# Layer 2 of a fused attention pair with a mixture of experts: q and k projected transposed and kept in fp32, rotation moved to VectorE, orders within units rewritten

**Trace summary.** The page is one execution under the profiler, slowest core; times in us unless marked ns, Lnnn a source line. Parts: engine busy times, 40 slices in busy tenths (PEclk is TensorE's granted clock), DMA queues, the critical chain, the costliest instruction groups (busy, mean ns, idle before and its releaser), DMA issues.

```text
span 1525.9 us, 32446 instructions
## 1 busy us (share of the span) xinstructions
PE 1454.5 (95%) x9056; PEld 1267.6 (83%) x9056; DVE 1267.1 (83%) x3263; ACT 879.4 (58%) x2329; POOL 594.2 (39%) x634
## 2 busy tenths in 40 slices
PE   5999999999999999998899999999999999998886
PEld 4888888888888887887778888888888888887785
DVE  6787667766777669999989999999999999998788
ACT  4666566656666556555455555555555555556864
POOL 3343333233333335555533333333333335453454
PEclk9999999999999999999999999999999999999998
DMA  4121111111121121212111122112111212110011
GB/s 138 63 74 64 69 62 55 55 69 69 48 69 55 69 87 58 96 69 76 63 55 69 69 83 69 63 54 83 69 62 62 82 69 70 48 55 29 1 35 62
DMA packets 57585, 98.96 MB, mean 65 GB/s; under 512 B 6864, under 2 KB 13264, under 8 KB 57552
## 3 DMA queue, kind: packets, MB, share of 16 engines
q1 hardware_dynamic: 57408, 98.51, 18.5%
q10 hardware_dynamic: 144, 0.07, 0.0%
HBM read 28.30 MB, written 4.19 MB: 21 GB/s over the span
## 4 chain that ended last, share of the span: by engine, by line
PE 59%; DVE 22%; issue 10%; ACT 5%; POOL 2%; DMA 1%; DVEq 0%; ACTq 0%; SPq 0%; POOLq 0%
PE ps_proj L1545 22%; PE ps_y L1620 10%; PE ps_s L1580 6%; PE ps_tr L1562 6%; PE ps_o L1607 5%; PE ps_tr L1594 4%; PE ps_o L1609 4%; DVE probs L983 4%; DVE rot_b L953 3%; DVE probs L972 3%; DVE scratch L943 2%; DVE qkT_low L919 2%; DVE qk L961 2%; ACT qkT_high L572 1%; DVE xn L901 1%
## 5 line engine op out<-in xcount | busy, mean ns | idle before, releaser
L414 POOL TENSOR_TENSOR rot_a<-scratch,rope_sb 128x512 f32<-128x512 f32 x128 | 183.9, 1439 | 246.8 <-DVE scratch L943 126.2
L1545 PE MATMUL ps_proj<-w_high,xq_high 128*128 (+1 forms) x504 | 212.9, 422 | 0.2 <-ACT v L611 0.2
L1545 PE MATMUL ps_proj<-w_high,xq_low 128*128 (+1 forms) x504 | 199.3, 396 | 0.0
L1545 PE MATMUL ps_proj<-w_low,xq_high 128*128 (+1 forms) x504 | 198.0, 393 | 0.0
L983 DVE TENSOR_SCALAR probs<-probs,inv_sum 128x256 f32<-128x256 f32 (+1 forms) x512 | 174.0, 382 | 9.1
L403 POOL TENSOR_TENSOR meansq<-sumsq,eps_sum 128x4 f32<-128x4 f32 x128 | 28.2, 220 | 380.7 <-DVE sumsq L924 380.7
L1620 PE MATMUL ps_y<-w_high,oT_high 128*128 (+1 forms) x512 | 157.8, 308 | 9.9 <-DVE oT_low L995 7.7
L1580 PE MATMUL ps_s<-qkT_high 128*128 128x256 f32 (+1 forms) x512 | 160.3, 313 | 5.3 <-DVE qkT_low L919 2.7
L1607 PE MATMUL ps_o<-probsT,v 128*128 128x256 f32 x512 | 154.5, 383 | 1.0 <-ACT probsT L586 0.6
L1562 PE MATMUL ps_tr<-ident_sb,qk 128*128 128x128 f32 x1024 | 144.9, 275 | 8.7 <-DVE qk L1301 5.0
L1594 PE MATMUL ps_tr<-ident_sb,probs 128*128 128x128 f32 x896 | 139.6, 276 | 10.3 <-DVE probs L983 8.1
(11 more groups left out here) (190 smaller groups left out, 4050.2 us busy)
## 6 DMA issues: line engine op xcount, KB each, us to landing
w_stage<-in_weights SPq DMA_DIRECT2D x64, 256.0 KB, 2.7
xq_high<-xT_high SPq DMA_DIRECT2D x63, 256.0 KB, 2.3
xq_low<-xT_low SPq DMA_DIRECT2D x63, 256.0 KB, 2.4
xv_high<-xT_high SPq DMA_DIRECT2D x63, 256.0 KB, 2.3
xv_low<-xT_low SPq DMA_DIRECT2D x63, 256.0 KB, 2.4
res<-in_x SPq DMA_DIRECT2D x14, 256.0 KB, 2.7
bias_sb<-in_bias_qk SPq DMA_DIRECT2D x4, 512.0 KB, 3.7
x_dram<-res SPq DMA_DIRECT2D x8, 256.0 KB, 2.1
```

The source lines that it names most:

```text
L414: pool.tensor_tensor(rot_a[:, i % 2].rearrange("p (h d) -> p h d", h=GH), scratch[:, i % 2].rearrange("p (h d) -> p h d", h=GH), cos, ALU. ...
L1545: last = pe.matmul(dst[:], src[a][:, c, t * P:(t + 1) * P], w_cols(base, 2 * m + c, 0, GW, w), start=(n == 0), stop=(n == 5))
```

**Old kernel.**

| what | value |
|---|---|
| time, median of 3 runs | 1527.13 us (1525.06 to 1527.86) |
| the profiled execution's own time | 1527.71 us |
| its span in the trace | 1525.9 us |
| TensorE busy | 1454.5 us, 95% of the span |
| VectorE busy | 1267.1 us, 83% |
| ScalarE busy | 879.4 us, 58% |
| GpSimd busy | 594.2 us, 39% |
| DMA queue of SyncE | 98.51 MB, 18.5% of 16 engines |
| TensorE busy from 600 to 770 us | 154.56 of 170 us |
| TensorE busy from 1200 to 1430 us | 216.28 of 230 us |

**Task.**

```python
q = (h @ wq + bq).reshape(b, s, H, HD).transpose(0, 2, 1, 3)
k = (h @ wk + bk).reshape(b, s, H, HD).transpose(0, 2, 1, 3)
v = (h @ wv + bv).reshape(b, s, H, HD).transpose(0, 2, 1, 3)
...
q = q * cos + _rotate_half(q) * sin
k = k * cos + _rotate_half(k) * sin
scores = jnp.einsum('bhqd,bhkd->bhqk', q, k) / math.sqrt(HD)
scores = jnp.where(causal[None, None], scores, jnp.finfo(jnp.float32).min)
probs = jax.nn.softmax(scores.astype(jnp.float32), axis=-1).astype(q.dtype)
out = jnp.einsum('bhqk,bhkd->bhqd', probs, v)
return out @ wo + bo
```

**Modification.** q and k of layer 2 are projected transposed, so that features lie on the partitions, with twelve matmuls of 256 columns in place of six of 512. ScalarE adds the bias from PSUM; transfers swap the two halves of 64 partitions; VectorE makes both products and the sum. The scores are single fp32 matmuls, causal as before. Transposes, high and low parts of q and k of layer 2, the rotation on GpSimd and the loads of a broadcast bias go. The tables of sines, cosines and biases are transposed once, ahead of unit 0. The orders of the units of both layers around the change of layer are rewritten. The orders of GpSimd, ScalarE, VectorE and TensorE in the plain unit of layer 2 are shown in this order in the cut diff:

```diff
+        qk_biased_sb = [rot_a[:, 0], rot_a[:, 1], rot_b[:, 0], rot_b[:, 1]]
+        qk_swapped_sb = [scratch[:, 0], scratch[:, 1], *(base_sum[:, i].rearrange("p t e -> p (t e)") for i in range(2))]
+        qkT_full = qk[:].rearrange("p (w n) c -> p w (n c)", w=2).rearrange("p w (h t) -> p w h t", h=GH)
...
+            def swap_halves(V, i):
+                sp.wait_ge(qk_biased, 4 * (V - UL) + i + 1)
+                for half in range(2):
+                    lo, hi = half * (P // 2), (1 - half) * (P // 2)
+                    sp.dma_start(qk_swapped_sb[i][lo:lo + P // 2], qk_biased_sb[i][hi:hi + P // 2]).then_inc(swap_in[i], 16)
...
-            def rotate_a(V, i):
-                n = 4 * (V - UL) + i
-                pool.wait_ge(qk_biased, n + 1)
-                if not isinstance(V, int) or V > UL or i >= 2:
-                    pool.wait_ge(qk_ready, 4 * V + i - 1)
-                cos = rope_sb[:, 0, i % 2].unsqueeze(1).to_broadcast([P, GH, D])
-                pool.tensor_tensor(rot_a[:, i % 2].rearrange("p (h d) -> p h d", h=GH),
-                                   scratch[:, i % 2].rearrange("p (h d) -> p h d", h=GH), cos,
-                                   ALU.mult).then_inc(rot_a_done, 1)
...
             def unit_2(U):
                 split_high(U)
                 split_low(U)
-                rotate_a(V, 0)
-                rotate_a(V, 1)
-                rotate_a(V, 2)
-                rotate_a(V, 3)
...
+            def add_bias(V, i, heads):
+                which, pair = i % 2, i // 2
+                act.wait_ge(proj_done, 6 * V + i + 1)
+                if not isinstance(V, int) or V > UL:
+                    act.wait_ge(rot_done, 4 * (V - UL) + i - 3)
+                for hh in range(2):
+                    head = bass.ds(heads + 2 * pair + hh, 1)
+                    last = act.activation(qk_biased_sb[i][:, hh * T:(hh + 1) * T], ps_proj[i % 2][:, hh * T:(hh + 1) * T],
+                                          ACT.Identity, bias=bias_sb[:, which, head] if which else bias_q_sb[:, head],
+                                          scale=1.0 if which else float(D) ** -0.5)
+                last.then_inc(qk_biased, 1)
...
             def unit_2(U):
-                copy_qkT(U, 0, 1)
-                copy_qkT(U, 1, 1)
-                copy_qkT(U, 2, 1)
-                copy_qkT(U, 3, 1)
+                exp_head(U, 0, 1)
+                exp_head(U, 1, 1)
+                add_bias(V, 0, heads_v)
+                add_bias(V, 1, heads_v)
+                copy_probsT(U, 0, 1)
+                exp_head(U, 2, 1)
+                copy_probsT(U, 1, 1)
+                exp_head(U, 3, 1)
+                add_bias(V, 2, heads_v)
+                o_high(U, 0, 1, heads)
+                add_bias(V, 3, heads_v)
+                copy_probsT(U, 2, 1)
+                copy_probsT(U, 3, 1)
+                o_high(U, 1, 1, heads)
+                copy_v(U, 0, V)
+                copy_v(U, 1, V)
...
-            def add_bias(V, i):
-                n = 4 * (V - UL) + i
-                dve.wait_ge(proj_done, 6 * V + i + 1)
-                if i >= 2:
-                    dve.wait_ge(rot_a_done, n - 1)
-                    dve.wait_ge(rot_b_done, n - 1)
-                if isinstance(V, int) and V % NB == 0 and i == 0:
-                    dve.wait_ge(bias_in, 16 * ((V - UL) // NB + 1))
-                bias = bias_sb[:, (i // 2) * GW:(i // 2 + 1) * GW]
-                dve.tensor_tensor(scratch[:, i % 2], ps_proj[i % 2][:], bias, ALU.add).then_inc(qk_biased, 1)
+            def qkT_pair(i):
+                return qkT_full[:, i % 2, 2 * (i // 2):2 * (i // 2) + 2]
+            def rotate_a(V, i):
+                dve.wait_ge(qk_biased, 4 * (V - UL) + i + 1)
+                if isinstance(V, int) and V == UL:
+                    dve.wait_ge(tr_done, transposes_before(V - 1, 0) + 4)
+                dve.wait_ge(s_done, 4 * (V - 1) + 2 * (i // 2) + 2)
+                cos = rope_sb[:, 0].unsqueeze(1).to_broadcast([P, 2, T])
+                dve.tensor_tensor(qkT_pair(i), qk_biased_sb[i].rearrange("p (h t) -> p h t", h=2), cos,
+                                  ALU.mult).then_inc(rot_a_done, 1)
             def rotate_b(V, i):
-                n = 4 * (V - UL) + i
-                dve.wait_ge(qk_biased, n + 1)
-                if not isinstance(V, int) or V > UL or i >= 2:
-                    dve.wait_ge(qk_ready, 4 * V + i - 1)
-                swapped = scratch[:, i % 2].rearrange("p (h s d) -> p h s d", h=GH, s=2)[:, :, ::-1, :]
-                sin = rope_sb[:, 1, i % 2].rearrange("p (s d) -> p s d", s=2).unsqueeze(1).to_broadcast([P, GH, 2, D // 2])
-                dve.tensor_tensor(rot_b[:, i % 2].rearrange("p (h s d) -> p h s d", h=GH, s=2), swapped, sin,
-                                  ALU.mult).then_inc(rot_b_done, 1)
+                dve.wait_ge(swap_in[i], 32 * (V - UL) + 32)
+                sin = rope_sb[:, 1].unsqueeze(1).to_broadcast([P, 2, T])
+                swapped = qk_swapped_sb[i].rearrange("p (h t) -> p h t", h=2)
+                dve.tensor_tensor(swapped, swapped, sin, ALU.mult).then_inc(rot_b_done, 1)
             def rotate_sum(V, i):
                 n = 4 * (V - UL) + i
                 dve.wait_ge(rot_a_done, n + 1)
                 dve.wait_ge(rot_b_done, n + 1)
-                dve.wait_ge(tr_done, 8 * V - (5 if i < 2 else 4))
-                dve.tensor_tensor(qk[:, i], rot_a[:, i % 2], rot_b[:, i % 2], ALU.add).then_inc(qk_ready, 1)
+                dve.tensor_tensor(qkT_pair(i), qkT_pair(i), qk_swapped_sb[i].rearrange("p (h t) -> p h t", h=2),
+                                  ALU.add).then_inc(rot_done, 1)
...
             def unit_2(U):
-                low_qkT(U, 0, 1)
-                low_qkT(U, 1, 1)
-                add_bias(V, 0)
-                low_qkT(U, 2, 1)
                 row_max(U, 0, 1)
-                low_qkT(U, 3, 1)
                 row_max(U, 1, 1)
                 normalise(U, 0, 1)
-                rotate_b(V, 0)
                 normalise(U, 1, 1)
                 row_max(U, 2, 1)
-                add_bias(V, 1)
-                add_bias(V, 2)
                 row_max(U, 3, 1)
+                rotate_a(V, 0)
+                normalise(U, 2, 1)
+                rotate_b(V, 0)
+                normalise(U, 3, 1)
                 rotate_b(V, 1)
-                normalise(U, 2, 1)
-                normalise(U, 3, 1)
                 rotate_sum(V, 0)
                 o_low(U, 0, 1, heads)
+                rotate_a(V, 1)
+                rotate_sum(V, 1)
+                rotate_a(V, 2)
+                rotate_a(V, 3)
                 rotate_b(V, 2)
-                add_bias(V, 3)
-                rotate_sum(V, 1)
+                o_low(U, 1, 1, heads)
                 rotate_sum(V, 2)
-                o_low(U, 1, 1, heads)
                 rotate_b(V, 3)
                 rotate_sum(V, 3)
                 add_y(U)
...
+            def project_T(i, base):
+                which, pair = i % 2, i // 2
+                for hh in range(2):
+                    n = 0
+                    for c in range(NE):
+                        for a, w in PASSES:
+                            lo = base + (2 * which + c) * GW + (2 * pair + hh) * D
+                            last = pe.matmul(ps_proj[i % 2][:, hh * T:(hh + 1) * T], w_part[w][:, lo:lo + D], xq_part[a][:, c],
+                                             start=(hh == 0 and n == 0), stop=(n == 5), skip_group_check=True)
+                            n += 1
+                last.then_inc(proj_done, 1)
...
+                if layer == 1 and m < 2:
+                    project_T(i, base)
+                    return
...
+            def transpose_tables():
+                for n in range(2 * NT):
+                    pe.transpose(ps_s[1][:, n * P:(n + 1) * P], rope_rows[:, n // NT, n % NT], ident_sb[:])
+                pe.transpose(ps_s[0][:, 0:2 * H], bias_rows, ident_sb[0:2 * H, 0:2 * H]).then_inc(tables_done, 1)
...
             def scores(U, h, layer, bank_free=None):
-                if h % 2 == 0:
+                if layer == 0 and h % 2 == 0:
                     pe.wait_ge(qkT_low_done, 4 * U + h + 2)
+                if layer == 1 and h % 2 == 0:
+                    pe.wait_ge(rot_done, 4 * (U - UL) + h + 2)
                 if bank_free is not None:
                     pe.wait_ge(*bank_free)
+                if isinstance(U, int) and U == 0 and h == 0:
+                    pe.wait_ge(tables_copied, 1)
                 bank_read = exp_done if layer == 0 else max_done
                 if h >= 2:
                     pe.wait_ge(bank_read, 4 * U + h - 1)
                 for t in range(NT):
                     n = T if layer == 0 or t else P
+                    if layer == 1:
+                        last = pe.matmul(ps_s[h % 2][:, t * T:t * T + n], qkT_full[:, 0, h, t * P:(t + 1) * P],
+                                         qkT_full[:, 1, h, 0:n], start=(t == 0), stop=True, skip_group_check=True)
```

(237 more changed lines are left out.)

448 lines of the change are left out of this document (195 added, 253 removed).

**Estimate beforehand.** The prediction took TensorE to bound layer 2's plain units: -61 us of its work, +10 us longer chain, +2 us tables, -6 us idle time make -55 us, so 1472 us, with a range of 1456 to 1494 us.

**After the run.** Faster: a run takes 6.1% less time than it did.

The changed kernel takes 1434.72 us (median of 4 runs, 1434.28 to 1434.96), against 1527.49 us for the kernel before in the same comparison. The ratio is 0.9393, with a 95% interval of 0.9377 to 0.9409. The forecast was 1472 us with a range of 1456 to 1494 us: the direction was right, but the gain is 93 us where 55 us were forecast.

What follows compares the result with a forecast made beforehand.

Steps and rivals of the forecast that it cites:

- TensorE sets the pace in layer 2: Plain units of layer 2: TensorE, busy 338.44 of 340 us, limits at 20.0 us a unit; its savings come off the end.
- all 32 units of layer 2 give about 1.6 us each: Layer 2: TensorE loses 1.9 us a unit, about 61 us over 32 units, against 0.3 us a unit for longer waits.
- 6 us of idle time: Two table stretches where TensorE idles 15 and 14 us: less VectorE and GpSimd work and rewritten orders give back 6 us.
- the longer chain of bias, transfer and rotation: Layer 2 units: this chain, with less TensorE work to hide softmax of heads 0 and 1, costs 0.3 us each, 10 us in all.
- TensorE's own work shrinks by 1.9 us a unit: Layer 2 units: sixteen transposes save about 1.5 us, four heads' scores 0.4 us; the projections keep their columns.
- The 0.77 us of a head: Old layer 2 scores: a head's six fp32r matmuls take 0.77 us start to start, against 0.65 us for the fp32 form.
- VectorE would have room at 16 of 18 us: Layer 2 units: VectorE loses bias and low parts, gains the cosine product, and does not become the limit.
- late transfers of the swapped halves: Each unit: late transfers make the next unit's scores wait over 2 us; time ends near 1535 us; chance of slower 0.04.
- the tables cost 2 us ahead of unit 0: Before unit 0: an allowance of 2 us for the tables.

**Why the prediction was right in direction and too small.**

The main cause of the measured 93 us is that the change took two things away at once. TensorE lost 16 transposes of q and k in each unit of layer 2, which take 1.75 us. And GpSimd lost the cosine product, which had been slowing VectorE and through it made TensorE wait. With that product cut to 8 of each head's 128 columns and nothing else changed, the kernel before took 1502.1 us, 25.7 us less, and TensorE had no wait left in the 23 plain units, which carry no layer norm. From there to the changed kernel these units fall by another 1.78 us each, 41.0 us in all, and that is TensorE's own work; in the traces another 28 us go in the other units and behind them, only in part for the same transposes.

Either thing put back costs more than half of the gain. With the 16 transposes back in the changed kernel it took 1491.4 us, 56.7 us more. With the cosine product back on GpSimd it took 1485.4 us, 50.7 us more. The two overlap and are not shares of 93.

- *That TensorE sets the pace in layer 2, so that what it loses comes off the end.* This step failed. It was read from TensorE's busy share, 338.44 of 340 us. With a third of the score matmuls kept and 16 a unit left out, the kernel before still took 1525.66 us in place of 1527.8. Its chain of waits was a ring through TensorE, ScalarE's copy, VectorE's low part and scaling, and back, about 10 us on TensorE in each 20 us. Two limits lay close together in a plain unit: this ring at about 20.0 us and TensorE's own work at 19.68 us. That the forecast gain came off the end at all was in part luck: by the chain, the transposes lay on that ring, and the VectorE work behind them went as well. That is a reading of the chain; the transposes were not taken out of the kernel before alone. The Trainium skill warns in "Trainium Kernel Development and Optimization", Performance Expectations, that matmul busy time is a bad metric for how close a kernel is to roofline, as matmuls are pipelined. This trace agrees in that the share says little here: 99.5% busy before and 100% after, for 20.02 and 17.90 us a unit.
- *That all 32 units of layer 2 give about 1.6 us each, and 6 us of idle time come on top.* This was the largest part of the miss, 17 of 38 us. The 1.6 us are the 1.9 us of TensorE's work less 0.3 us for a longer chain. The nine units that also carry layer norms or the change of layer gave 37.1 us (16.1 us in units 31 to 33, 21.0 us in 57 to 62), where 9 x 1.6 + 6 makes 20.4 us. VectorE was busy for 134.1 of 139.7 us in the last six of before, and they took 23.3 us each against 20.0 us for the others; the stretch averaged in the table, 1200 to 1430 us, hid that. So the step that was priced far too low is what these units get from less work on VectorE and GpSimd. Cutting GpSimd's cosine product to 8 columns a head was by itself worth 25.7 us, 13.1 of them in these six units. What units 31 to 33 gave beyond that and the transposes came with their new orders, which were not run by themselves.
- *That the longer chain of bias, transfer and rotation costs 0.3 us a unit.* It costs nothing there: in the plain units the changed kernel's chain is TensorE's alone. The sign was wrong, since it was the kernel before that had such waits, 20.03 us a unit against the 19.68 us that its TensorE work takes without them. The plain units gave 2.13 us each, 49.0 us in all, where 23 x 1.6 makes 37 us.
- *That TensorE's own work shrinks by 1.9 us a unit, 1.5 in the transposes and 0.4 in the scores.* The sum held, its terms less so: with no waits on either side the difference is 19.68 - 17.90 = 1.78 us. The transposes take 1.75 us. In the chain of the kernel with the narrow cosine product, the old scores take 2.77 us a unit (0.70, then three times 0.69):

```profile
1006.11 0.70 PE ps_s L1580 x6
...
1020.30 1.39 PE ps_proj L1545 x6
```

  The new ones take 2.63 us and the new projections 1.43 us each in place of 1.39:

```profile
1004.11 1.31 PE ps_s L1683 x8
1005.42 2.87 PE ps_proj L1605 x24
...
1008.30 0.66 PE ps_s L1683 x4
```

  The 0.77 us of a head was read from a place behind transposes. In the kernel with the narrow cosine product, where TensorE does not wait, the timeline gives 0.77 to 0.78 us from start to start for the three heads behind transposes and 0.69 us for the one behind a projection, while the chain gives 0.69 or 0.70 us for all four. For eight transposes it is the other way round, 0.79 us by the timeline and 0.87 us by the chain. So the saving in the scores, 0.4 us a unit, was put too high, as it measured 0.14 us; the transposes were put too low by 0.25 us; and the projections, taken at no cost, cost 0.04 us each. That these errors nearly cancel and the sum held is luck.
- *That VectorE would have room at 16 of 18 us.* Right: 15.6 of 17.9 us.
- *That late transfers of the swapped halves could turn the gain around.* It did not happen: in the plain units of the changed kernel no engine waits for them.
- *That the tables cost 2 us ahead of unit 0.* Nothing: the first addition to y starts at 51.43 us before and at 51.48 us after.

What is not settled is why the ring of before stays at 18.94 us a unit with one pass of scores, a narrow cosine product and narrow low parts, when TensorE alone would need about 17.8 us (19.68 less the 1.9 us of the passes). Its transposes of q and k and the order of VectorE's unit are what remains; neither was changed alone. Nor were the new orders run by themselves, neither those of layer 2 nor that of the last units of layer 1, which goes with -2.1 us. In the plain units the orders cannot be what makes the 1.78 us, as TensorE waits in neither of the two kernels compared there; whether they alone would have ended the waits of the kernel before is open.

**What to carry to other kernels.**

When two engines are both over 90% busy, ask the chain of waits which work lies on the ring, and price only that: work removed beside the ring was worth next to nothing here (16 matmuls a unit, 2.2 us of 1527.8), and less work beside TensorE can be worth a lot when it ends TensorE's waits (25.7 us for a narrower product on GpSimd). Price units of different kinds apart, each by its own period, before a saving per unit is multiplied by their number. Before an operation is left on GpSimd, or moved to it, look for VectorE operations that TensorE waits for soon and that would run beside it.

**What the runs showed of the hardware.**

A product on GpSimd can hold up a VectorE operation that runs beside it by up to about its own length. In the kernel before, GpSimd's timeline and then VectorE's have these rows:

```profile
1003.45 1.30 POOL L414 TENSOR_TENSOR rot_a<-scratch,rope_sb 128x512 f32<-128x512 f32 x1 [2.54 <-DVE qk L961]
```

```profile
1003.29 0.87 DVE L995 SCALAR_TENSOR_TENSOR oT_low<-ps_o,bv_sb,oT_high 128x256 fp32r<-128x256 f32 x2
1004.08 1.22 DVE L953 TENSOR_TENSOR rot_b<-scratch,rope_sb 128x512 f32<-128x512 f32 x1
...
1005.22 0.68 DVE L943 TENSOR_TENSOR scratch<-ps_proj,bias_sb 128x512 f32<-128x512 f32 x1
```

The sine product starts while GpSimd works and takes 1.22 us in place of the 0.68 us that it takes elsewhere; it ends some 0.6 us after GpSimd's does at 1004.75 us. It goes the other way too: GpSimd's next product starts at 1006.58 us, while a sum on VectorE that began at 1006.42 us still runs, and takes 1.68 us in place of 1.30 us. Not every operation is held: the low parts of the outputs (L995), which read one of their tiles from PSUM, took 0.87 us for two beside GpSimd's product, and 0.88 us in the changed kernel with GpSimd idle. With the cosine product on GpSimd in the changed kernel, two scalings of probabilities of 128 x 128 took 2.51 us in place of 0.55 us, and ended 0.14 us after the two products, which began 0.13 us ahead of them. The Trainium skill, "SBUF — State Buffer", Who interferes with whom, says that only the port pair which VectorE and GpSimd share causes contention and that it is an exclusive lock; that a VectorE instruction with two SBUF inputs contends with a GpSimd instruction that reads SBUF; and, of VectorE in a two-port mode, that whoever issues first has the pair for the whole instruction while the other blocks fully. These rows agree: the second to start is held until about the end of the first, and not slowed in proportion. Whether the scalings run in such a mode the trace does not show.

The other new figure is of TensorE: at a granted clock of 1.00, a plain fp32 matmul of 128 x 128 weights over 256 and one over 128 columns took 0.65 us together, while the three fp32r passes over the same two widths took 0.69 us, so the plain fp32 product of this shape is no dearer than the split one, and needs no high and low parts.
